# Row 0's mix products of two features in turn, and the use of feature 1 ahead of the mixes of features 2 and 3

## The chip, the cores and the metric

The kernel is one program on all 8 cores of a Trainium2 chip. Each core works on its own two sequences of 512 tokens and 256 channels and no core talks to another. The metric is the device time of the slowest core, in microseconds. TensorE is written PE below where it stands in rows, VectorE DVE, ScalarE ACT, GpSimd POOL.

## What is computed

A block of three layers with residuals: a linear attention with data-dependent mixing and decay (A), a mixture of 16 experts plus 2 shared ones (FFN), a delta rule attention (B), and the FFN again. The part that matters here is the head of layer A. For each of the four features f = 0 to 3 (decay w, key k, value v, receptance r):

```python
xx  = pad(x)[:, :-1] - x                       # the token before, less this one
m   = tanh((x + xx * maa_x) @ maa_w1)          # [T, 4 * 32]
mix = m[:, 32*f:32*f+32] @ maa_w2[f]           # [T, 256], contraction over 32 only
xf  = x + xx * (maa_f + mix)
w = time_decay + tanh(xw @ decay_w1) @ decay_w2;   rates = exp(mean of w over each head)
k, v, r = xk @ Wk, xv @ Wv, xr @ Wr
```

The rates give the decays between tokens; scores of r and k times these decays, times v, plus a state carried from 64 to 64 tokens, give the output of layer A.

Beside that the kernel brings the FFN's float32 weights into pairs of float16 numbers (a high and a low part). For that it needs each expert's norm: squares of all gate weights and up weights, their sums over columns, a root, a maximum over partitions, then factors with which the weights are scaled.

## The kernel before

Each of the two sequences of a core is a "row" in the code: row 0 and row 1. All layers of row 0 and row 1 are laid over each other. What stands when on an engine is set by a list written out by hand, `SCHEDULE_1` for the first half of the program: a name such as `mix.0.2` is stage `mix`, row 0, feature 2. `follow` walks through that list on each engine, and where the engine has a function of that name it issues its instructions. So every engine has the same order of stages, in strict order, and semaphores hold them together.

Outputs of TensorE go to a ring of three PSUM banks (`Ring`). `fills` says which fills a stage makes and in which order. The n-th fill takes bank n mod 3 and waits until the fill three before it has been emptied (`take`). Whoever reads a fill waits for the count of fills so far (`wait_fill`).

The stages of the head of row 0, with lines of the kernel before:

- `mix_in.0` turns x (PE L750), ACT copies it to `xt` (L941), DVE makes `xx` (L1132) and the first mixed input (L1135); `mix_first.0` is PE L758 and ACT's tanh into `tm` (L945).
- `mix.0.f` on PE (L765): two matmuls, one for each half of the 256 channels, `W2[32f:32f+32]` by `TM[32f:32f+32]`, contraction 32, in row group f of the array (`tile_position`). DVE drains each half (L1145), both into `XF[f % 2]`, then adds x to both halves at once (L1150) and raises `mixed`.
- `use.0.0` is PE L775 and ACT's tanh into `dt` (L954). `use.0.1` and `use.0.2` are the keys and values, 8 matmuls each (PE L783), copied by ACT (L964). `use.0.3` is PE L790 and ACT L966 (`rT`).
- `decay_rates.0`: PE L799 (DT by DWM), ACT's exp into `we` (L970), then DVE's spread (L1154) and POOL's L1272 from it.
- `squares.0` and `squares.1` on ACT (L913), two halves each, of gate and up; `norms_sum` on PE (L721, 36 matmuls each); `norms_root` DVE L1039 and POOL L1246; `norms_turn` DVE L1044 and PE L728; `norms_max` DVE L1051, L1052 and PE L732; `factors` DVE L1056 to L1064.
- `high.0.0` on ACT: 18 scalings of the gate weights (L921) and a cast (L924). `prep.0`: PE turns the keys (L822).
- `norm_x.1` is the layer norm of row 1, on DVE L258 to L275 with POOL L268.
- `ffn_turn.0` begins the FFN of row 0, PE L329, much later.

The matmuls here are float32, and each leaves two records in the trace, one for each of its two passes.

Of the kernel before, what the change touches and what calls it, by code (L numbers as in the profile page):

```python
# [7 lines left out]
P = 128  # L8
NT = T // P
NH = C // P  # L10
# [30 lines left out]
    spread_next.0.1 high.1.1 inter.0.1 project_y.0.0 mix.1.2 args.0.2 low.1.1.0 norm_y.0.1 turn_y.0.1 down_norms.0
    scores.0.2 down_norms.1 spread_next.0.2 use.1.1 low.1.1.1 intra.0.2 inter.0.2 project_y.0.1 args.0.3 norm_y.0.2
    decay_rates.1 turn_y.0.2 norm_x1.0.0 scores.0.3 down_square project_y.0.2 intra.0.3 norm_x1.0.1 down_most.0
    down_most.1 use.1.2 down_turn down_max rates_first.1 down_root norm_x1.0.2 inter.0.3 down_scale norm_y.0.3
    prep.1 mix.1.3 decays.1 turn_y.0.3 project_y.0.3 down_parts.0 norm_x1.0.3 down_parts.1 args.1.0 use.1.3
    ffn_turn.0 route.0 +1 rank_groups.0 spread_first.1 +1 scores.1.0 +1 products.1 +1 rank_experts.0 args.1.1
    weigh.0 +2 intra.1.0 +4 decayed_first.1 parts.0 spread_next.1.0 +1 inter.1.0 +1 norm_y.1.0 +2 scores.1.1 +1
    turn_y.1.0 +3 spread_next.1.1 +2 intra.1.1 +4 inter.1.1 project_y.1.0 +1 norm_y.1.1 +1 args.1.2 +2 scores.1.2
    turn_y.1.1 +2 intra.1.2 +1 spread_next.1.2 inter.1.2 +1 norm_y.1.2 args.1.3 +3 project_y.1.1 +1 norm_x1.1.0 +2
    turn_y.1.2 +1 scores.1.3 +4 intra.1.3 +1 inter.1.3 +3 project_y.1.2 +4 norm_y.1.3 norm_x1.1.1 +10 turn_y.1.3 +6  # L50
# [1893 lines left out]
```

## Time and profile before

| | us |
|---|---|
| median of 3 runs | 698.86 |
| lowest, highest | 697.61, 762.05 |
| the profiled execution, time | 700.01 |
| its span, core 1, the slowest of 8 | 698.2 |
| spans of the other cores | 687.3 to 693.9 |

The profile is that of core 1 in one execution, whose own time was 700.01; its span, from the first to the last instruction, is 698.2. PE was busy 86% of it, DVE 62%, ACT and POOL 35% each. Times in the rows below count from the start of the span.

### The profile page before, as it was taken

The page shows a single profiled execution, that of the slowest core. Times are in us where ns is not written, and L with a number is a line of the kernel's source. Part 1 is how long each engine was busy: PE and PEld are TensorE (multiplying, and loading weights), DVE is VectorE, ACT ScalarE, POOL GpSimd, SP SyncE. Part 2 cuts the span into 40 slices and gives each one's busy share as a digit, 9 for nine tenths or more (in the row PEclk, how much of TensorE's full clock was granted, in tenths as well). Part 3 has the DMA queues.
Part 4 walks back from the last instruction along what each step waited for, and adds up shares of the span by engine and source line. Part 5 has one row for each costly group of instructions (what it writes and reads, how often), then busy time and mean ns, then how long its engine had stood idle before and what let it go on. Part 6 is the DMA issues. An engine that isn't in the chain of part 4 may idle for free.

```text
span 698.2 us, 11440 instructions; the slowest of 8 cores (687.3 to 698.2 us)
## 1 busy us (share of the span) xinstructions
PE 599.0 (86%) x4526; PEld 373.7 (54%) x4526; DVE 434.3 (62%) x882; ACT 244.9 (35%) x501; POOL 247.8 (35%) x221
## 2 busy tenths in 40 slices
PE   1798886987899999787989979965699999979996
PEld 0274332764456666464545556754476666645654
DVE  3443669887957766466479964489945445773433
ACT  0346832415233323254523315510222222423332
POOL 1042588634335322237543326530102121223232
PEclk9997878987789999989999999985699999999999
DMA  7700003000021012020422020110212110114220
GB/s 215 236 1 0 1 18 118 3 0 1 1 77 32 31 46 61 1 91 13 96 92 73 33 62 6 22 37 1 60 19 92 35 43 32 30 33 120 61 61 31
DMA packets 35783, 34.71 MB, mean 50 GB/s; under 512 B 19601, under 2 KB 25810, under 8 KB 35218
## 3 DMA queue, kind: packets, MB, share of 16 engines
q1 hardware_dynamic: 35730, 33.98, 16.8%
q8 instruction: 36, 0.59, 0.4%
q14 instruction: 17, 0.14, 0.1%
HBM read 30.69 MB, written 3.28 MB: 49 GB/s over the span
## 4 chain that ended last, share of the span: by engine, by line
PE 35%; DVE 9%; DMA 5%; POOL 2%; ACT 2%; issue 2%; SPq 1%; POOLq 0%; DVEq 0%
PE bank L350 13%; PE bank L387 7%; PE bank L1601 2%; PE bank L1585 2%; PE bank L1591 2%; PE bank L1499 2%; PE bank L1571 2%; DMA fb_spread<-fb_weights 2%; PE bank L1547 2%; PE bank L1529 1%; DMA solved<-t_scratch 1%; POOL fb_hp L470 1%; DVE q L1733 1%; DVE fb_h L566 1%; DVE fb_th L557 1%
## 5 line engine op out<-in xcount | busy, mean ns | idle before, releaser
L470 POOL TENSOR_TENSOR fb_hp<-fb_h,fb_hp 128x512 f16<-128x512 f32 x54 | 64.5, 1195 | 165.8 <-ACT fb_hp L459 165.8
L387 PE MATMUL bank<-WD,fb_hp 128*128 128x256 f16 x648 | 80.3, 273 | 8.0 <-POOL fb_hp L470 7.9
L387 PEld LDWEIGHTS bank<-WD,fb_hp 128*128 128x128 f16 x648 | 61.6, 98 | 28.9 <-POOL fb_hp L470 13.7
L557 DVE TENSOR_TENSOR fb_th<-fb_th,fb_spread 128x512 f32<-128x512 f32 x48 | 36.4, 758 | 62.8 <-ACT fb_th L451 50.4
L459 ACT CAST fb_hp<-fb_h 128x512 f16<-128x512 f32 x54 | 33.4, 618 | 87.7 <-DVE fb_h L566 87.6
L350 PE MATMUL bank<-fb_xt,WU 128*128 128x512 f16 x216 | 54.6, 383 | 2.6 <-DVE fb_h L566 2.6
L350 PE MATMUL bank<-fb_xt,WG 128*128 128x512 f16 x216 | 56.0, 390 | 0.1
L451 ACT ACTIVATE fb_th<-bank,FS 128x512 f32<-128x512 f32 x54 | 37.1, 687 | 45.0 <-PE bank L350 45.0
L566 DVE SCALAR_TENSOR_TENSOR fb_h<-bank,FU,fb_th 128x512 f32<-128x512 f32 x54 | 40.5, 749 | 8.5 <-PE bank L350 3.9
L470 POOL TENSOR_TENSOR gate_down<-gate_down 128x512 f16<-128x512 f32 x18 | 21.3, 1185 | 53.6 <-ACT gate_down L459 53.6
L268 POOL TENSOR_TENSOR ve<-ve,consts 128x1 f32<-128x1 f32 (+1 forms) x20 | 16.0, 800 | 66.2 <-DVE ve L263 63.2
L350 PEld LDWEIGHTS bank<-fb_xt,WU 128*128 128x128 f16 x216 | 20.6, 99 | 27.4 <-DVE fb_h L566 4.0
L1782 DVE TENSOR_TENSOR d_s<-bank,consts 128x256 f32<-128x256 f32 x30 | 12.7, 423 | 31.7 <-PE bank L1601 31.5
L1272 POOL TENSOR_TENSOR wm<-we,consts 128x512 f32<-128x512 f32 x16 | 20.6, 1306 | 31.0 <-ACT we L970 30.9
L350 PEld LDWEIGHTS bank<-fb_xt,WG 128*128 128x128 f16 x216 | 20.9, 100 | 18.6 <-issue 3.0
L387 PE MATMUL bank<-WD,gate_down 128*128 128x256 f16 x216 | 27.7, 278 | 2.3 <-POOL gate_down L470 2.3
L350 PE MATMUL bank<-gate_down,WG 128*128 128x512 f16 x108 | 28.2, 393 | 0.3 <-DVE gate_down L487 0.3
L1571 PE MATMUL bank<-d_s,kbT 128*32 128x128 f32 x128 | 21.7, 296 | 7.7 <-DVE d_s L1782 7.6
L350 PE MATMUL bank<-gate_down,WU 128*128 128x512 f16 x108 | 28.1, 393 | 0.0
L1672 ACT COPY vp<-bank 32x256 f32<-32x256 f32 x32 | 11.6, 363 | 46.0 <-PE bank L1571 45.5
L387 PEld LDWEIGHTS bank<-WD,gate_down 128*128 128x128 f16 x216 | 21.2, 100 | 11.0 <-POOL gate_down L470 4.6
L350 PE MATMUL bank<-qT,WU 128*128 128x512 f16 x108 | 26.3, 379 | 0.1
(321 smaller groups left out, 1286.5 us busy)
## 6 DMA issues: line engine op xcount, KB each, us to landing
fb_spread<-fb_weights SPq DMA_DIRECT2D x48, 256.0 KB, 3.2
up<-fa_weights SPq DMA_DIRECT2D x12, 256.0 KB, 3.2
gate_down<-in_gate SPq DMA_DIRECT2D x1, 2304.0 KB, 15.1
up<-in_up SPq DMA_DIRECT2D x1, 2304.0 KB, 20.7
gate_down<-in_down SPq DMA_DIRECT2D x1, 2304.0 KB, 10.4
X<-in_x SPq DMA_DIRECT2D x2, 512.0 KB, 13.7
WR<-in_w_rkvo SPq DMA_DIRECT2D x1, 1024.0 KB, 7.7
gate_down<-fa_weights SPq DMA_DIRECT2D x4, 256.0 KB, 3.0
```

What stands on the lines that cost most here:

```text
L268: pool.tensor_tensor(ve[row][:, a:b, 1], ve[row][:, a:b, 0], K32["nhalf"][:, 0:b - a], ALU.pow)\
L350: last = pe.matmul(bank[:, :], w[:, pw, a, e * EH:e * EH + EH], self.xt[k][:, px, a, :], start=a == 0 and n == 0, stop=a == NH - 1 and n == 2)
L387: last = pe.matmul((YA, YB)[t // 2][:, (t % 2) * C:(t % 2) * C + C], self.hp[:, e % 2, ph, t * P:t * P + P], WD[:, pw, e, :], start=e == 0 ...
L451: act.activation(self.th[:, :], GB[:, :], ACT.Silu, scale=FS[:, e:e + 1]).then_inc(self.s["tanh"], 1)
L459: act.copy(self.hp[:, e % 2, 0, :], self.h[:, :]).then_inc(self.s["hi"], 1)
L470: eng.tensor_tensor(self.hp[:, e % 2, 1, :], self.h[:, :], self.hp[:, e % 2, 0, :], ALU.subtract)\
L557: dve.tensor_tensor(th, th, self.spread[r % SLOTS], ALU.mult).then_inc(self.s["wd"], 1)
L566: dve.scalar_tensor_tensor(self.h[:, :], UBK[:, :], self.up_factor[:, e:e + 1], th, ALU.mult, ALU.mult).then_inc(self.s["h"], 1)
L1272: pool.tensor_tensor(WM[:, n, :].rearrange("p (h q) -> p h q", q=RQ), WE[row][:, i * RH + 8 * n:i * RH + 8 * n + 8].unsqueeze(2).to_broadc ...
L1499: last = pe.matmul(b[:, :], XT[:, a, i * P:i * P + P], WKV[:, a, :], start=a == 0, stop=a == NH - 1)
L1547: last = pe.matmul(b[32 * (h % 4):32 * (h % 4) + 32, at:at + P], xs[:, 2 * n + j, 32 * h:32 * h + 32], TB[:, 2 * n + j, h, :], start=True, ...
L1571: last = pe.matmul(KS[rows, a * P:a * P + P], KBT[row][:, a, toks], S[:, a, :], start=False, stop=a == NH - 1)
```

## The change

The list: `use.0.1` comes directly behind `use.0.0`, then `mix.0.2` and `mix.0.3` follow each other, and only then `decay_rates.0` and `squares.1`. `mix.0.3` thereby leaves its old place behind `factors`.

The mixes: for row 0 PE issues at `mix.0.0` the four products of features 0 and 1, and at `mix.0.2` those of 2 and 3, in the order half 0 of both features, half 1 of both. `mix.0.1` and `mix.0.3` issue nothing on PE any more. Row 1 stays as it was. `fills` follows, so the fills of the ring come in the new order. DVE still drains feature by feature.

```diff
-    norm_x.0 decay_weights mix_in.0 rates_first.0 mix_first.0 squares.0 mix.0.0 mix.0.1 use.0.0 mix.0.2
-    decay_rates.0 squares.1 use.0.1 norm_x.1 norms_root norms_sum.0 norms_sum.1 prep.0 use.0.2 norms_turn high.0.0
-    norms_max factors mix.0.3 mix_in.1 low.0.0.0 use.0.3 decays.0 spread_first.0 args.0.0 high.0.1 mix_first.1
+    norm_x.0 decay_weights mix_in.0 rates_first.0 mix_first.0 squares.0 mix.0.0 mix.0.1 use.0.0 use.0.1 mix.0.2
+    mix.0.3 decay_rates.0 squares.1 norm_x.1 norms_root norms_sum.0 norms_sum.1 prep.0 use.0.2 norms_turn high.0.0
+    norms_max factors mix_in.1 low.0.0.0 use.0.3 decays.0 spread_first.0 args.0.0 high.0.1 mix_first.1 scores.0.0
...
+            def mix_fills(row, f):
+                if row == 1:
+                    return [("mix", row, f, a) for a in range(NH)]
+                return [("mix", row, g, a) for a in range(NH) for g in (f, f + 1)] if f % 2 == 0 else []
+
...
-                        "mix": [("mix", *n, 0), ("mix", *n, 1)],
+                        "mix": mix_fills(*n) if name == "mix" else [],
...
-                        part = slice(32 * f, 32 * f + 32)
-                        for a in range(NH):
-                            pe.matmul(early(row).take(pe, ("mix", row, f, a))[:, :], W2[part, a * P:a * P + P], TM[part, :],
-                                      start=True, stop=True, tile_position=(32 * f, 0)).then_inc(early(row).filled, 1)
+                        for name, row, g, a in mix_fills(row, f):
+                            part = slice(32 * g, 32 * g + 32)
+                            pe.matmul(early(row).take(pe, (name, row, g, a))[:, :], W2[part, a * P:a * P + P], TM[part, :],
+                                      start=True, stop=True, tile_position=(32 * g, 0)).then_inc(early(row).filled, 1)
```

Lines behind the new function are 5 higher in the kernel after, so L765 there is L770, L799 is L804, L970 is L975, L913 is L918.

PE, from the mixes of features 0 and 1 to the sums of the weights' squares, before (banks 5 to 7 are the ring; one row is one or several matmuls of the program):

```order
L765 MATMUL bank5<-tm,W2 128x512 [waits ring0_emptied,ring2_emptied]
L765 MATMUL bank6<-tm,W2 128x512 [waits ring1_emptied]
L765 MATMUL bank7<-tm,W2 128x512 [waits ring2_emptied]
L765 MATMUL bank5<-tm,W2 128x512 [waits ring0_emptied]
L775 MATMUL bank6<-xf,DW1 64x512 [waits ring1_emptied,loaded_projections,r0_mixed]
L775 MATMUL bank6<-xf,DW1 64x512
L765 MATMUL bank7<-tm,W2 128x512 [waits ring2_emptied]
L765 MATMUL bank5<-tm,W2 128x512 [waits ring0_emptied]
L799 MATMUL bank6<-DWM,dt 128x16 [waits ring1_emptied,decay_weights]
L799 MATMUL bank6<-DWM,dt 128x16 x3
L783 MATMUL bank7<-WR,xf 128x256 [waits ring2_emptied,loaded_projections,r0_mixed]
```

The same place now, behind the mixes of features 0 and 1, whose four rows read as before:

```order
L780 MATMUL bank6<-xf,DW1 64x512 [waits loaded_projections,ring1_emptied,r0_mixed,ring2_emptied]
L780 MATMUL bank6<-xf,DW1 64x512
L788 MATMUL bank7<-WR,xf 128x256 [waits ring2_emptied,loaded_projections,r0_mixed]
L788 MATMUL bank7<-WR,xf 128x256 x3
L788 MATMUL bank5<-WR,xf 128x256 [waits ring0_emptied]
L788 MATMUL bank5<-WR,xf 128x256 x3
L770 MATMUL bank6<-tm,W2 128x512 [waits ring1_emptied,ring2_emptied]
L770 MATMUL bank7<-tm,W2 128x512 [waits ring2_emptied]
L770 MATMUL bank5<-tm,W2 128x512 [waits ring0_emptied]
L770 MATMUL bank6<-tm,W2 128x512 [waits ring1_emptied]
L804 MATMUL bank7<-DWM,dt 128x16 [waits decay_weights,ring1_emptied,ring2_emptied]
L804 MATMUL bank7<-DWM,dt 128x16 x3
```

The keys (L788) have moved ahead of the mixes of 2 and 3, and the decay rates (L804) stand behind all four of these, in bank 7, which the first half of feature 3 has filled before them.

ACT at the same place, before, from the squares of gate to the turned keys:

```order
L913 ACTIVATE WD<-gate_down 128x2304 x2
L954 ACTIVATE dt<-bank 64x512
L970 ACTIVATE we<-bank 128x64
L913 ACTIVATE WD<-up 128x2304 x2
L964 COPY k<-bank 128x512 x2
L985 COPY kT<-bank 128x512 x2
```

And now:

```order
L918 ACTIVATE WD<-gate_down 128x2304 x2
L959 ACTIVATE dt<-bank 64x512
L969 COPY k<-bank 128x512 x2
L975 ACTIVATE we<-bank 128x64
L918 ACTIVATE WD<-up 128x2304 x2
L990 COPY kT<-bank 128x512 x2
```

The two copies of the keys have moved ahead of the exp; the squares of up stand behind the exp, as before.

## Rows read from the trace of the kernel before

**Rows 1.** Spans of the cores and their mean clock.

```profile
core 0: 693.0 us, clock 0.910
core 1: 698.2 us, clock 0.922
```

**Rows 2.** Timelines, core 0 (first, third) and core 1: start, us, what, [idle before]

```profile
53.62 7.29 ACT L921 ACTIVATE gate_down<-gate_down,rs 128x256 f32<-128x256 f32 x18 [5.33 <-DVE FH L1064]
...
58.31 7.29 ACT L921 ACTIVATE gate_down<-gate_down,rs 128x256 f32<-128x256 f32 x18 [5.66 <-DVE FH L1064]
...
164.26 1.07 PE L329 MATMUL bank<-consts,N 128*128 128x128 f32 x8 [0.72 <-issue]
...
168.94 1.07 PE L329 MATMUL bank<-consts,N 128*128 128x128 f32 x8 [0.67 <-issue]
```

**Rows 3.** Windows, core 1: busy us of each engine, granted clock, DMA share, GB/s.

```profile
core 1: us, PE busy (x) PEld busy (x) DVE busy (x) ACT busy (x) POOL busy (x), PEclk, DMA share, GB/s
58.30:75.20 16.90, 14.06 (x47) 7.31 (x45) 9.50 (x7) 16.86 (x36) 7.38 (x4) 0.80 0.00 0
```

**Rows 4.** Timeline of PE, 25 to 60 us.

```profile
25.33 4.98 PE L765 MATMUL bank<-tm,W 32*128 32x512 f32 x8 [0.69 <-ACT tm L945]
31.27 3.67 PE L775 MATMUL bank<-xf,DW 128*64 128x512 f32 x4 [0.97 <-DVE xf L1150]
34.88 3.78 PE L765 MATMUL bank<-tm,W 32*128 32x512 f32 x4
38.58 1.89 PE L799 MATMUL bank<-DWM,dt 128*128 128x16 f32 x8
40.31 5.54 PE L783 MATMUL bank<-WR,xf 128*128 128x256 f32 x16
45.69 1.94 PE L721 MATMUL bank<-one,WD 128*128 128x1 bf16 x72
47.49 1.08 PE L822 MATMUL bank<-consts,k 128*128 128x128 f32 x8
48.41 3.62 PE L783 MATMUL bank<-WR,xf 128*128 128x256 f32 x16
54.71 0.37 PE L728 MATMUL bank<-consts,norm 128*36 128x128 f32 x1 [2.69 <-DVE norm L1044]
...
56.35 3.77 PE L765 MATMUL bank<-tm,W 32*128 32x512 f32 x4
```

**Rows 5.** Timeline of POOL, the powers of the norms.

```profile
47.95 6.39 POOL L1246 TENSOR_TENSOR rnorm<-norm,consts 128x18 f32<-128x18 f32 x2 [3.46 <-DVE norm L1039]
```

**Rows 6.** Timeline of DVE, 27 to 48 us.

```profile
27.43 0.75 DVE L1145 SCALAR_TENSOR_TENSOR xf<-bank,MAA,xx 128x512 f32<-128x512 f32 x1 [5.30 <-PE bank L765]
...
31.14 1.40 DVE L1145 SCALAR_TENSOR_TENSOR xf<-bank,MAA,xx 128x512 f32<-128x512 f32 x2
...
44.53 1.38 DVE L275 TENSOR_SCALAR N<-X,mv,ve 128x256 f32<-128x256 f32 x4 [1.13 <-POOL ve L268]
47.67 0.20 DVE L1039 TENSOR_SCALAR norm<-bank 128x36 f32<-128x36 f32 x1 [1.76 <-PE bank L721]
```

**Rows 7.** Timeline of ACT, 40 to 45 us.

```profile
40.51 0.22 ACT L970 ACTIVATE we<-bank 128x64 f32<-128x64 f32 x1 [4.93 <-PE bank L799]
40.63 4.13 ACT L913 ACTIVATE WD<-up 128x2304 bf16<-128x2304 f32 x2
```

**Rows 8.** Timeline of PE, cut to 40.2 to 43.8 us.

```profile
40.31 3.76 PE L783 MATMUL bank<-WR,xf 128*128 128x256 f32 x8
```

**Rows 9.** Windows of core 1: PE alone (three rows), then all engines.

```profile
51.90:54.70 2.80, 0.12 (x1) 0.93 0.00 0
54.70:64.20 9.50, 8.52 (x18) 0.50 0.00 0
64.60:69.20 4.60, 4.60 (x26) 1.00 0.00 0
...
76.00:110.00 34.00, 31.89 (x215) 15.01 (x216) 21.57 (x31) 18.93 (x42) 24.17 (x15) 0.77 0.21 64
```

More of the change, by code:

```diff
@@ L35 @@
 SCHEDULE_1 = """
-    norm_x.0 decay_weights mix_in.0 rates_first.0 mix_first.0 squares.0 mix.0.0 mix.0.1 use.0.0 mix.0.2
-    decay_rates.0 squares.1 use.0.1 norm_x.1 norms_root norms_sum.0 norms_sum.1 prep.0 use.0.2 norms_turn high.0.0
-    norms_max factors mix.0.3 mix_in.1 low.0.0.0 use.0.3 decays.0 spread_first.0 args.0.0 high.0.1 mix_first.1
-    scores.0.0 intra.0.0 products.0 decayed_first.0 inter.0.0 low.0.0.1 norm_y.0.0 high.1.0 args.0.1 mix.1.0
-    spread_next.0.0 turn_y.0.0 low.0.1.0 low.0.1.1 low.1.0.0 mix.1.1 scores.0.1 use.1.0 intra.0.1 low.1.0.1
@@ L41 @@
[L41 to L50, printed above, removed]
@@ L51 @@
-    norm_x1.1.2 +4 project_y.1.3 +11 norm_x1.1.3 +26 ffn_out.0
+    norm_x.0 decay_weights mix_in.0 rates_first.0 mix_first.0 squares.0 mix.0.0 mix.0.1 use.0.0 use.0.1 mix.0.2
+    mix.0.3 decay_rates.0 squares.1 norm_x.1 norms_root norms_sum.0 norms_sum.1 prep.0 use.0.2 norms_turn high.0.0
+    norms_max factors mix_in.1 low.0.0.0 use.0.3 decays.0 spread_first.0 args.0.0 high.0.1 mix_first.1 scores.0.0
+    intra.0.0 products.0 decayed_first.0 inter.0.0 low.0.0.1 norm_y.0.0 high.1.0 args.0.1 mix.1.0 spread_next.0.0
@@ new lines @@
+    turn_y.0.0 low.0.1.0 low.0.1.1 low.1.0.0 mix.1.1 scores.0.1 use.1.0 intra.0.1 low.1.0.1 spread_next.0.1 high.1.1
+    inter.0.1 project_y.0.0 mix.1.2 args.0.2 low.1.1.0 norm_y.0.1 turn_y.0.1 down_norms.0 scores.0.2 down_norms.1
+    spread_next.0.2 use.1.1 low.1.1.1 intra.0.2 inter.0.2 project_y.0.1 args.0.3 norm_y.0.2 decay_rates.1 turn_y.0.2
+    norm_x1.0.0 scores.0.3 down_square project_y.0.2 intra.0.3 norm_x1.0.1 down_most.0 down_most.1 use.1.2 down_turn
+    down_max rates_first.1 down_root norm_x1.0.2 inter.0.3 down_scale norm_y.0.3 prep.1 mix.1.3 decays.1 turn_y.0.3
@@ new lines @@
+    project_y.0.3 down_parts.0 norm_x1.0.3 down_parts.1 args.1.0 use.1.3 ffn_turn.0 route.0 +1 rank_groups.0
+    spread_first.1 +1 scores.1.0 +1 products.1 +1 rank_experts.0 args.1.1 weigh.0 +2 intra.1.0 +4 decayed_first.1
+    parts.0 spread_next.1.0 +1 inter.1.0 +1 norm_y.1.0 +2 scores.1.1 +1 turn_y.1.0 +3 spread_next.1.1 +2 intra.1.1
+    +4 inter.1.1 project_y.1.0 +1 norm_y.1.1 +1 args.1.2 +2 scores.1.2 turn_y.1.1 +2 intra.1.2 +1 spread_next.1.2
+    inter.1.2 +1 norm_y.1.2 args.1.3 +3 project_y.1.1 +1 norm_x1.1.0 +2 turn_y.1.2 +1 scores.1.3 +4 intra.1.3 +1
@@ L52 @@
+    inter.1.3 +3 project_y.1.2 +4 norm_y.1.3 norm_x1.1.1 +10 turn_y.1.3 +6 norm_x1.1.2 +4 project_y.1.3 +11
+    norm_x1.1.3 +26 ffn_out.0
 """
```

## The prediction

> **What bounds the kernel now.** I read in this order: the spans of the cores, then the timelines of the first 75 us engine by engine (the change lies wholly there), then one mark 110 us later on two cores. The page's chain of waits is no help, since what it lists lies far behind the change.
>
> The slowest core is core 1, 5.2 us behind core 0 [rows 1]. The reader should see where that comes from. ScalarE begins to scale the gate weights (`high.0.0`, L921) at 58.31 on core 1 and at 53.62 on core 0, 4.69 apart; TensorE begins `ffn_turn.0` (L329) at 168.94 and 164.26, 4.68 apart [rows 2]. A head start of 4.7 us at L921 is thus still 4.7 us at L329 and about 5 at the end. Whatever L921 loses, the kernel loses.
>
> Why that is so: from L921 on, ScalarE is busy 16.86 of 16.9 us [rows 3], in the order scale, cast, `xt` of row 1, `rT` of row 0, and all later work of row 0 hangs on these. So what decides is when L921 can start. It waits for the table of weight norms. Backwards on core 1: VectorE's factors, TensorE's turn of the norms L728 at 54.71 [rows 4], GpSimd's powers L1246, 6.39 us from 47.95 [rows 5], VectorE's L1039 at 47.67 [rows 6], TensorE's 72 column sums L721 from 45.69 [rows 4], and these need the squares of `up`, L913 on ScalarE. ScalarE works in its written order and starts these squares at 40.63, just after the exp of row 0's decay rates, L970 at 40.51 [rows 7]. The exp needs `decay_rates.0` on TensorE, L799 at 38.58 [rows 4]. I call the start of the exp e; e is 40.51 now.
>
> **The change part by part.** No instruction is added or removed. Three things move.
>
> *1. The four mixes of features 0 and 1 in turn.* Today the order is 0/half 0, 0/half 1, 1/half 0, 1/half 1. They take 4.98 us for 8 records (each float32 matmul makes two passes), while the two mixes of feature 2 alone, one row group, take 3.78 for 4 records [rows 4]. Eight in a row would be near 7.5, so two row groups already overlap. The last of the four is besides held by its bank: VectorE must empty it first, with L1145 at 27.43 for 0.75, done 28.2 [rows 6]. This holds in either order. I cost the reordering at 0. From below it could give one pass of two, 0.9 us (3.78/4); from above 0. One side effect: the ring of three banks now gives `use.0.0` (L775) the bank of feature 1's first half. VectorE empties that one in the first half of L1145 at 31.14, done 31.9 [rows 6]; L775 now starts at 31.27 [rows 4]. Cost +0.6.
>
> *2. `use.0.1` (keys, L783) before the mixes of 2 and 3.* TensorE is free from L775 at 31.9+3.6 = 35.5. The first eight key records took 3.76, where sixteen of the same shape took 3.62 from 48.41 on [rows 4, 8]: TensorE ran at its lower level (1.2 GHz) until about 44, though the clock column shows nothing for that time. Sixteen slow ones are 16 x 0.43 = 6.9, so the mixes of 2 and 3 start at 42.4 instead of 34.88.
>
> *3. `decay_rates.0` after all four mixes.* This is the expensive one. L799 no longer follows the mixes of 2 alone. Its bank was last that of feature 3's first half, which VectorE empties only after it has taken both halves of feature 2 and done their sum L1150. The same sequence stands in today's trace for features 0 and 1: mixes start 25.33, third drain over 31.14+0.75 = 31.89 [rows 4, 6], that is 6.56. So L799 starts at 42.4+6.56 = 49.0; up to 0.9 earlier if the clock rises near 44 as now. From L799 to the exp it is 1.93 at the low level [rows 4, 7], about 1.1 at the full one. So e lies between 49.2 and 50.9; I take 50.1, 9.6 later. Queued behind the exp on ScalarE are the squares of `up`; behind the same result stand GpSimd's rates and VectorE's spread L1154, and behind that row 1's norm. The copies of the keys, which move ahead of the exp, do not help, as nobody is waiting for them there.
>
> *Down the chain.* Squares over at e+4.25 = 54.35 (two of L913, 4.13, after a gap of 0.12 [rows 7]). 36 of the 72 sums are left then: 1.0 (half of 1.94 [rows 4]) to 1.9 if slow, 55.4 to 56.3. VectorE is ready for L1039 at e+5.40 = 55.5, as L275 ends at 44.53+1.38 now [rows 6]. So L1039 comes at about 56.0, +8.3. It is less than e loses, since today the sums wait for the keys on TensorE (40.31+5.54), which is gone. By the powers L728 would come at 54.71+8.3 = 63.0.
>
> Here a new wait is possible. On TensorE the turn L728 stands behind the transposes of the keys L822 (1.08) and the values L783 (3.62) [rows 4]. Today these end at 52.0, well ahead. Now they start only at 56.3. At the full level they end at 61.0 and are hidden. At the low level they take 1.7+6.9 and end at 64.9. Which one? Today TensorE idled from 51.9 to 54.7 and was granted 0.50 from 54.7 to 64.2 though it was then busy for 8.5 of 9.5 us [rows 9]. In the changed kernel it has nothing from about 51.2 (rates, first 36 sums) to 54.4, as long a gap, so I take the low level until about 64: L728 at 64.5, +9.8.
>
> The Trainium skill says the same in "TensorE: Matmul & The Clock Gate", section "Why this matters for your kernels": idle gaps between bursts of matmuls drop the clock to half, and sustained work brings it back. By that rule the price is +9.8, without it +8.3; the trace agrees (0.50 behind a gap of 2.8).
>
> *What is gained.* Mixes 3 leave the stretch behind the norms (3.77 at 56.35 [rows 4]) and two pairs run side by side, 5.0 for four instead of 3.78+3.77: 2.6 us less of TensorE. But in that stretch L921 to `rT` on ScalarE is the bound, and TensorE's R products would be early, not late. Gain 0.
>
> The same skill in "TensorEngine Tiling (Array Packing)", section "Tiling Modes", says that different tiles load and multiply in parallel, which speaks for the change. By it TensorE saves up to half of the mixes; the sum of the time stays as it is, because no pair of mixes ends the wait for L921.
>
> **Sum.** The profiled execution took 700.01 with a span of 698.2. 700.0 + 9.8 = 709.8. It stood 1.15 above the median of the runs shown, 698.86. So 708.7.
>
> **The rivals.**
> (a) *Hidden.* The delay of e is absorbed: 698.9, give or take 3. For: VectorE and GpSimd have idle time to 58 us. Against: cores 0 and 1 show no absorption in 110 us. It would need ScalarE to square `up` before the exp, and its order forbids that.
> (b) *TensorE was the bound from 56 to 67 us.* Then taking 3.77 of mixes out brings L790 and `rT` forward: 698.9 - 3.8 = 695. For: TensorE is busy 14.06 of 16.9 there. Against: ScalarE is busy 16.86 of them [rows 3].
> (c) *No low level.* TensorE stays at the full level over the gap, the values are hidden: 698.9+8.3 = 707.2. With the drain of feature 3 also early (e 49.2): 706.3.
> (d) *Slower beyond the forecast.* The stretch behind L921 loses clock. The mechanism: TensorE has the R products done early, then idles until ScalarE arrives, and row 0's scores come at the low level. For: gaps and low level go together all over this stretch; from 76 to 110 TensorE was granted 0.77 on average, 15.6 of 34 us at the low level [rows 9]. Against: from 64.6 to 69.2, with work at hand, it had the full one [rows 9]. If the mean fell to 0.65, 8.2 us more would be at the low level, and where TensorE is the bound half of them is lost: 4.1 more, 712.8, and 714 if all of its part were the bound. It decides where that mean is under 0.65.
>
> **How the numbers follow.** Forecast, +9.8 with (c) in its range: 0.74. (a) 0.09, (b) 0.07, (d) 0.10. The unknowns of the forecast are e (49.2 to 50.9), the sums (1.0 or 1.9) and the level (63.0 or 64.9 for L728), in sum +7.5 to +11.5; which core ends last moves by its own gaps in the clock, as the 5.2 between cores 0 and 1 shows, some 2 us more either way. Range 703.5 to 714: it leaves out (a), (b) and the tail of (d). Faster or slower by over 2%, about what a measurement of this kernel can tell from no change, are 684.9 and 712.8. Slower by over 2%: (d) and a little of the forecast, 0.11. Faster: 0.02. Within: 0.87.
>
> **What would show it.** Right: in the new profile the mixes of 0 and 1 still take about 5.0; the exp starts near 50 and the squares of `up` right behind; GpSimd's powers near 56.3; the turn of the norms at 63 to 65, right behind the values; L921's successor at 66.6 to 68.5; `ffn_turn.0` 8 to 10 later than 168.94; the span up by the same. Wrong: powers near 56 but `ffn_turn.0` less than 5 later (something absorbs), or the exp before 46 (the bank of feature 3 is not what it waits for).

## The result, and the profile of the kernel after

The changed kernel takes 700.13 us in the median beside 697.42 for the kernel before on the same chip: a ratio of 1.0046, interval 1.0028 to 1.0065. That ratio makes it 3.2 us slower. The forecast was 708.7, 9.8 slower, with a range from 703.5 to 714. Medians hold all executions and ratios only those in which no core was held at a lower clock than the others; the profiled execution of the kernel after, 713.83, had cores 0 and 1 held so, which is why its rows are read on core 2, and on the chip of `e9` to `e12` most executions were of that kind, which leaves their ratios wide or missing.

The first view is the spans of the cores:

```profile
core 0: 712.0 us, clock 0.882
core 1: 705.4 us, clock 0.879
core 2: 690.6 us, clock 0.921
```

The timeline of PE on core 2, which answers to [rows 4]. Lines behind the new function are 5 higher: L770 is the mixes, L788 keys and values, L804 the decay rates, L726 the column sums, L733 the turn of the norms.

```profile
21.47 4.98 PE L770 MATMUL bank<-tm,W 32*128 32x512 f32 x8 [0.69 <-ACT tm L950]
28.17 3.65 PE L780 MATMUL bank<-xf,DW 128*64 128x512 f32 x4 [1.72 <-DVE xf L1150]
31.74 4.14 PE L788 MATMUL bank<-WR,xf 128*128 128x256 f32 x16
35.82 3.15 PE L770 MATMUL bank<-tm,W 32*128 32x512 f32 x8
40.68 1.86 PE L804 MATMUL bank<-DWM,dt 128*128 128x16 f32 x8 [1.71 <-DVE xf L1150]
...
46.97 1.10 PE L726 MATMUL bank<-one,WD 128*128 128x1 bf16 x36 [3.49 <-ACT WD L918]
47.93 1.95 PE L827 MATMUL bank<-consts,k 128*128 128x128 f32 x8
49.67 5.32 PE L788 MATMUL bank<-WR,xf 128*128 128x256 f32 x16
55.16 0.27 PE L733 MATMUL bank<-consts,norm 128*36 128x128 f32 x1 [0.16 <-DVE norm L1049]
```

The mixes of 2 and 3 start 14.35 us behind the first mix; the forecast had 42.4 - 25.33 = 17.1. Sixteen keys took 4.14 us, not 6.9, and the four mixes behind them 3.15 where the first four took 4.98: TensorE was at its upper level almost from the first key on. Windows of the same core (us, PE busy, granted clock, DMA share, GB/s) show where it fell:

```profile
32.70:39.40 6.70, 6.22 (x23) 1.00 0.00 0
39.50:53.10 13.60, 8.93 (x97) 0.50 0.01 2
```

It fell just behind the four mixes, in the idle time of 1.71 us ahead of L804, and so before the gap of 3.49 us began. The decay rates took 1.86, where `e2` below has 1.07, and the values 5.32. The turn starts 0.17 behind the values.

The timelines of ACT, POOL and DVE on the same core, which answer to [rows 7], [rows 5] and [rows 6]:

```profile
42.58 0.23 ACT L975 ACTIVATE we<-bank 128x64 f32<-128x64 f32 x1 [6.07 <-PE bank L804]
42.70 4.13 ACT L918 ACTIVATE WD<-up 128x2304 bf16<-128x2304 f32 x2
...
58.43 7.30 ACT L926 ACTIVATE gate_down<-gate_down,rs 128x256 f32<-128x256 f32 x18 [2.81 <-DVE FH L1069]
```

```profile
48.38 6.40 POOL L1251 TENSOR_TENSOR rnorm<-norm,consts 128x18 f32<-128x18 f32 x2 [1.82 <-DVE norm L1044]
```

```profile
37.05 1.54 DVE L1150 SCALAR_TENSOR_TENSOR xf<-bank,MAA,xx 128x512 f32<-128x512 f32 x2 [7.04 <-PE bank L770]
38.69 1.23 DVE L1155 TENSOR_TENSOR xf<-xf,xt 128x1024 f32<-128x1024 f32 x1
39.83 1.41 DVE L1150 SCALAR_TENSOR_TENSOR xf<-bank,MAA,xx 128x512 f32<-128x512 f32 x2
41.34 1.23 DVE L1155 TENSOR_TENSOR xf<-xf,xt 128x1024 f32<-128x1024 f32 x1
42.84 0.70 DVE L1159 COPY N<-we 128x1024 f32<-128x1024 f32 x1 [0.27 <-ACT we L975]
...
46.60 1.38 DVE L275 TENSOR_SCALAR N<-X,mv,ve 128x256 f32<-128x256 f32 x4 [1.13 <-POOL ve L268]
48.11 0.20 DVE L1044 TENSOR_SCALAR norm<-bank 128x36 f32<-128x36 f32 x1
```

The exp starts 21.11 us behind the first mix; on core 1 before it was 15.18 [rows 4, 7]. L1044 starts at 48.11, when two things have just ended: the last sums on PE (46.97 + 1.10 = 48.07) and row 1's norm on DVE (46.60 + 1.38 = 47.98). The row names no releaser, and either would have held it. The forecast had put both behind the exp alone.

Since cores start their work up to some us apart, I compare marks counted from each core's own first mix, as means over the eight cores of one profiled execution each. The columns are the starts of the exp; of the root (L1039 before, L1044 after); of `high.0.0` (L921, L926); of the first product of scores on VectorE (L1169, L1174); of row 0's first, third and last `project_y` on VectorE (L1226, L1231); and of `ffn_turn.0` (L329). The other kernels of the study stand in it too; their ratios are with the experiments.

```
                        exp   root  high  score y0    y2     y3     ffn_turn
before                  14.5  21.7  32.3  53.9  86.5  112.7  135.9  143.0
after                   20.3  25.8  36.1  56.0  86.8  113.6  138.6  145.9
e1_turn_only            14.2  21.2  31.6  53.2  85.4  112.1  136.0  143.4
e2_move_only            17.4  25.7  36.1  55.9  86.8  113.1  138.8  146.0
e3_rates_behind_keys    14.9  26.0  36.6  56.5  87.3  113.9  139.1  146.2
e4_norm1_ahead          20.4  25.9  36.3  56.1  87.0  113.5  138.4  145.6
e5_double_squares       13.8  23.5  33.8  55.4  87.4  114.4  139.5  146.7
e6_keys_first           15.9  22.8  33.2  54.7  86.5  112.7  138.6  145.8
e7_both_ahead           14.3  20.8  31.1  51.0  83.0  109.1  135.3  142.4
e8_sums_first           11.7  18.5  34.2  54.1  85.4  112.0  137.1  144.3
e9_both_unpaired        13.8  20.6  30.9  50.7  82.6  109.7  134.7  142.0
e10_y_ahead             14.1  21.0  31.3  51.1  83.0  110.6  132.1  144.4
e11_before_y_ahead      14.0  20.8  31.2  52.9  85.4  111.9  133.8  146.0
e12_filler              14.3  20.9  31.2  51.0  83.1  109.9  132.9  140.2
e13_filler_again        14.3  21.2  31.5  51.3  83.2  109.5  131.0  138.2
e14_unpaired_filler     13.4  20.0  30.3  50.1  82.0  108.1  129.5  136.7
e15_after_filler        20.6  26.2  36.5  56.3  87.2  113.8  135.5  142.6
e16_before_filler       14.2  21.3  31.8  53.5  85.9  112.2  133.6  140.7
```

After less before: exp +5.8, root +4.1, high +3.8, score +2.1, y0 +0.3, y2 +0.9, y3 +2.7, ffn_turn +2.9, and the time +3.2. The delay is not carried one to one: it is made, all but lost, and made again.

Two cautions on this table. First, its means mix two kinds of cores, and how many there are of each differs from one execution to the next. In the kernel before the first four mixes took 4.98 us on five cores, whose exp starts at 15.2, and 3.1 to 3.6 on three, whose exp starts at 13.4. In after it is four cores (exp at 20.7 to 21.5) and four (19.2 to 19.7). Cores of like kind give +5.9 to +6.0 for the exp and +4.2 to +4.6 for the root, so the large steps stand, but a difference of some tenths between two rows is not to be read. Second, the marks end at `ffn_turn.0`, and from there to the end lie 525 us more, which I did not follow. `e8` is 1.3 later than before at that mark and 3.8 in the time by its ratio; `e16` is 2.3 earlier there and not faster in the time. A step at the marks is thus shown to within about 3 us of the time at best.

### The profile page after: what moved, and what is told of

It reads as the page before. It is cut to its first block, busy times and chain, and to the rows that moved or that the text cites. A ratio compares the mean times of both kernels' runs of the same rounds, so it can differ in the third digit from the quotient of the medians.

```text
span 712.0 us, 11440 instructions; the slowest of 8 cores (690.2 to 712.0 us)
## 1 busy us (share of the span) xinstructions
PE 611.1 (86%) x4526; PEld 379.7 (53%) x4526; DVE 430.5 (60%) x882; ACT 245.5 (34%) x501; POOL 246.9 (35%) x221
## 4 chain that ended last, share of the span: by engine, by line
PE 34%; DVE 10%; POOL 3%; DMA 3%; issue 2%; ACT 2%; SPq 1%; POOLq 0%; DVEq 0%
PE bank L350 14%; PE bank L387 7%; PE bank L1606 2%; PE bank L1596 2%; PE bank L1590 2%; PE bank L1504 2%; PE bank L1576 2%; POOL fb_hp L470 1%; PE bank L1552 1%; DVE q L1738 1%; DMA solved<-t_scratch 1%; PE bank L1534 1%; POOL ss L1829 1%; DVE fb_h L566 1%; DVE inverses L1741 1%
## 5 line engine op out<-in xcount | busy, mean ns | idle before, releaser
L387 PEld LDWEIGHTS bank<-WD,fb_hp 128*128 128x128 f16 x648 | 61.8, 98 | 27.7 <-POOL fb_hp L470 12.3
L268 POOL TENSOR_TENSOR ve<-ve,consts 128x1 f32<-128x1 f32 (+1 forms) x20 | 15.5, 775 | 71.8 <-DVE ve L263 71.6
L350 PEld LDWEIGHTS bank<-fb_xt,WU 128*128 128x128 f16 x216 | 20.8, 100 | 26.0 <-issue 3.5
L387 PE MATMUL bank<-WD,gate_down 128*128 128x256 f16 x216 | 32.4, 308 | 2.3 <-POOL gate_down L470 2.3
L350 PE MATMUL bank<-gate_down,WG 128*128 128x512 f16 x108 | 32.0, 434 | 0.0
L350 PE MATMUL bank<-gate_down,WU 128*128 128x512 f16 x108 | 32.0, 435 | 0.0
L387 PEld LDWEIGHTS bank<-WD,gate_down 128*128 128x128 f16 x216 | 23.2, 109 | 13.9 <-issue 5.2
L1576 PE MATMUL bank<-d_s,kbT 128*32 128x128 f32 x128 | 20.3, 283 | 9.6 <-DVE d_s L1787 9.5
L545 DVE SCALAR_TENSOR_TENSOR gate_down<-gate_down,bank 128x512 f32<-128x512 f32 x18 | 12.4, 687 | 25.4 <-ACT gate_down L453 25.1
L1677 ACT COPY vp<-bank 32x256 f32<-32x256 f32 x32 | 11.6, 362 | 45.3 <-PE bank L1576 44.8
```

What stands on the lines that cost most here:

```text
L268: pool.tensor_tensor(ve[row][:, a:b, 1], ve[row][:, a:b, 0], K32["nhalf"][:, 0:b - a], ALU.pow)\
L350: last = pe.matmul(bank[:, :], w[:, pw, a, e * EH:e * EH + EH], self.xt[k][:, px, a, :], start=a == 0 and n == 0, stop=a == NH - 1 and n == 2)
L387: last = pe.matmul((YA, YB)[t // 2][:, (t % 2) * C:(t % 2) * C + C], self.hp[:, e % 2, ph, t * P:t * P + P], WD[:, pw, e, :], start=e == 0 ...
L1576: last = pe.matmul(KS[rows, a * P:a * P + P], KBT[row][:, a, toks], S[:, a, :], start=False, stop=a == NH - 1)
```

## The experiments

The theory was that the late exp makes the kernel slower. Its rivals were that VectorE's place in the list does it, that the products in turn do something, and that later stretches change the sum.

**Which part of the change.** `e1_turn_only` keeps the list of before and issues only features 0 and 1 in turn; `e2_move_only` has the new list and issues feature by feature.

`e1` against before, with the loop over `mix_fills` of the kernel after:

```diff
-                        "mix": [("mix", *n, 0), ("mix", *n, 1)],
+                        "mix": mix_fills(*n) if name == "mix" else [],
...
+                if row == 1 or f > 1:
+                    return [("mix", row, f, a) for a in range(NH)]
+                return [("mix", row, g, a) for a in range(NH) for g in (0, 1)] if f == 0 else []
```

`e2` against after:

```diff
-                if row == 1:
-                    return [("mix", row, f, a) for a in range(NH)]
-                return [("mix", row, g, a) for a in range(NH) for g in (f, f + 1)] if f % 2 == 0 else []
+                return [("mix", row, f, a) for a in range(NH)]
```

> The list of before, and only the four mixes of row 0's features 0 and 1 in turn. Mine (late exp): the pairs cost nothing but the bank of use.0.0, 0.75 us of wait on VectorE's third drain, so the exp of the rates comes 0.7 later after the first mix than before (mean of the cores 14.5), and the time rises by 0.7 (0.1%). Rival (the order in two row groups itself costs, by its semaphores or by what it does to the clock): the exp 2 to 3 later and the time up by 2 to 3, most of what the whole change costs (3.2).

> The list of after, but the mixes of row 0 feature by feature as before. Mine: the exp is late because of the list, so the time is at least that of after, 1.0046 of before, and up to 1.5 us more, since four mixes in a row take longer than two pairs; exp 20 to 22 after the first mix. Rival (pairs cost): near before, under 1.002.

`e1`: 0.9998 (0.9969 to 1.0027). On five of its cores the exp starts 0.7 later than on cores of like kind before (15.9 for 15.2, 14.1 for 13.4), as expected; on the other three, at 11.8 to 13.7, TensorE was already at its upper level for part of feature 2's mixes and for the rates, which pulls the mean down to 14.2. `e2`: 1.0037 (1.0013 to 1.0061), with the exp at 17.4 and not at the 20 to 22 expected. The list does it. The timeline of PE of `e2`, core 2, against the one of after: here the four products of features 2 and 3 are issued feature by feature.

```profile
21.95 4.98 PE L768 MATMUL bank<-tm,W 32*128 32x512 f32 x8 [0.69 <-ACT tm L948]
...
36.03 3.15 PE L768 MATMUL bank<-tm,W 32*128 32x512 f32 x8
```

Both times are those of the kernel with the products in turn, 4.98 and 3.15, to the hundredth. One reason is the bank that the prediction named: the fourth product waits for VectorE's first drain. The first three end 1.98 us after the start in both orders, and then come these rows, of after and of `e2`:

```profile
37.85 0.29 PEld L770 LDWEIGHTS bank<-tm,W 32*128 32x128 f32 x2 [0.88 <-DVE xf L1150]
```

```profile
38.06 0.29 PEld L768 LDWEIGHTS bank<-tm,W 32*128 32x128 f32 x2 [0.88 <-DVE xf L1148]
```

Core 0 of `e2` then shows the second wait alone. PE first, then ACT, then DVE:

```profile
34.25 3.15 PE L768 MATMUL bank<-tm,W 32*128 32x512 f32 x8
37.34 1.07 PE L802 MATMUL bank<-DWM,dt 128*128 128x16 f32 x8
...
42.83 1.10 PE L724 MATMUL bank<-one,WD 128*128 128x1 bf16 x36 [3.49 <-ACT WD L916]
```

```profile
38.44 0.22 ACT L973 ACTIVATE we<-bank 128x64 f32<-128x64 f32 x1 [3.50 <-PE bank L802]
38.56 4.13 ACT L916 ACTIVATE WD<-up 128x2304 bf16<-128x2304 f32 x2
```

```profile
35.48 1.54 DVE L1148 SCALAR_TENSOR_TENSOR xf<-bank,MAA,xx 128x512 f32<-128x512 f32 x2 [6.75 <-PE bank L768]
...
45.53 1.38 DVE L275 TENSOR_SCALAR N<-X,mv,ve 128x256 f32<-128x256 f32 x4 [1.13 <-POOL ve L268]
46.83 0.19 DVE L1042 TENSOR_SCALAR norm<-bank 128x36 f32<-128x36 f32 x1
```

The squares end at 38.56 + 4.13 = 42.69 and the sums at 42.83 + 1.10 = 43.93; L1042 waits another 2.9 us for its turn on VectorE, which has been at the drains, the spread and row 1's norm since 35.48. In the means the exp is 2.9 earlier than after (17.4 for 20.3), the root 0.1. Most of the 2.9 comes from the ring: feature by feature, the decay rates get the bank of feature 2's second half, which is free sooner, and L802 follows the mixes without idle time and at the upper level (1.07 us for 1.86); `use.0.0` too has its bank 0.75 sooner. So the products in turn do delay the exp in the new list, and VectorE hides it.

**Undoing either wait, then both.** `e3` puts the decay rates and the squares back ahead of the mixes. `e4` puts row 1's norm ahead of them, and behind it `rates_first.0`, taken from the head of the list. `e7` does both.

The list after is the line with the minus; the lines with a plus are those of `e3`, `e4` and `e7`, in this order.

```diff
-    use.0.0 use.0.1 mix.0.2 mix.0.3 decay_rates.0 squares.1 norm_x.1
+    use.0.0 use.0.1 decay_rates.0 squares.1 mix.0.2 mix.0.3 norm_x.1
+    use.0.0 use.0.1 norm_x.1 rates_first.0 mix.0.2 mix.0.3 decay_rates.0 squares.1
+    use.0.0 use.0.1 norm_x.1 rates_first.0 decay_rates.0 squares.1 mix.0.2 mix.0.3
```

> The kernel after, with decay_rates.0 and squares.1 moved ahead of mix.0.2, right behind the keys. All times from the first mix, mean of the cores. S, the prediction's own cause (the squares of up behind the late exp set the norms): exp near 15 instead of 20.3, root of the norms back to 21.7 or 22, ratio to before at most 1.001. V, new after the run with the mixes unpaired, where the exp came at 17.4 and the root still at 25.7: VectorE's order sets it, row 1's norm stands behind the drains of all four mixes. Then the exp comes early and the root stays at 25.5 to 27; ratio 1.004 to 1.006.

> The kernel after, with row 1's norm (norm_x.1) ahead of mix.0.2 on VectorE and GpSimd, and the first rates of row 0 behind it on GpSimd; the exp stays late. S: root as after, 25.8, ratio 1.004 to 1.005. V alone: root down by 3 or more. If both bind at the same moment in the kernel after: root as after.

> Both moves together: row 1's norm and then the rates and squares ahead of the mixes of features 2 and 3. S alone and V alone each give what their single move gave. If both bind: exp near 15, VectorE through with the drains at 22, root near 22 instead of 25.8, ratio 0.999 to 1.001, which neither single move reaches.

`e3`: 1.0054 (1.0034 to 1.0073), exp 14.9 but root 26.0. `e4`: 1.0051 (1.0032 to 1.0070), exp 20.4, root 25.9. `e7`: 1.0000 (0.9979 to 1.0022), exp 14.3, root 20.8. Each alone gives back nothing of the root, both give back 5.0. On DVE of `e7`, core 2, the norm ends long before the root, and only the last drain and its sum stand between (the column sums on PE end at 43.7):

```profile
34.73 1.38 DVE L274 TENSOR_SCALAR N<-X,mv,ve 128x256 f32<-128x256 f32 x4 [1.13 <-POOL ve L267]
...
43.66 1.23 DVE L1154 TENSOR_TENSOR xf<-xf,xt 128x1024 f32<-128x1024 f32 x1
44.80 0.19 DVE L1043 TENSOR_SCALAR norm<-bank 128x36 f32<-128x36 f32 x1
```

**The price of a delay alone.** `e5` is the kernel before with the squares of `up` made twice on ScalarE: 4.1 us more between exp and sums, nothing moved. `e6` is the kernel before with only `use.0.1` moved ahead of `mix.0.2`.

`e5`:

```diff
+                        if m == 1:
+                            for a in range(NH):
+                                act.activation(SQ16[:, m, a, :], (G32, U32v)[m][:, a, :], ACT.Square).then_inc(w["again"], 1)
+                            act.wait_ge(w["again"], NH)
```

`e6`:

```diff
-    use.0.0 mix.0.2 decay_rates.0 squares.1 use.0.1 norm_x.1
+    use.0.0 use.0.1 mix.0.2 decay_rates.0 squares.1 norm_x.1
```

> The kernel before, with ScalarE's squares of up made twice (same result), 4.1 us more on ScalarE ahead of the norms. TensorE's keys hide part: on core 1 the squares end at 44.76 and TensorE is free for the sums at 45.69, so about 3.2 to 3.7 should arrive at the root of the norms. If a delay there is carried to the end one to one: +3.4 us, 1.005. If the stretch behind absorbs: under +1.5, 1.002.

> The list of before, but the keys (use.0.1) ahead of mix.0.2; the rates stay behind mix.0.2 and mix.0.3 in its old place; no pairs. Mine: the exp waits only for keys and two mixes, 17 after the first mix (before 14.5, after 20.3); squares of up and row 1's norm follow, so the root of the norms comes 0.5 to 1.5 later than before (21.7) and the time rises by about 1 (0.15%). Rival (keys ahead of the mixes is the costly part): the full 0.46%.

`e5`: 1.0043 (1.0013 to 1.0073), 3.0 us. The root comes 1.8 later in the means, with more cores of the early kind in this execution, and about 2.5 later on cores of like kind (24.8 for 22.3). That is under the 3.2 to 3.7 expected. But `ffn_turn.0` comes 3.7 later. So a delay can grow as well as shrink. `e6`: 1.0024 (1.0003 to 1.0046), exp 15.9 for the 17 expected, root +1.1, `ffn_turn.0` +2.8; the interval reaches from below the 0.15% that I expected up to the rival's 0.46%, so it does not decide between them.

**The sums ahead of the mixes.** `e8` has the squares, row 1's norm, the sums and the root ahead of the mixes of 2 and 3 (these lines stand in place of `use.0.0` to `high.0.0` of after).

```diff
+    use.0.0 decay_rates.0 squares.1 use.0.1 norm_x.1 norms_sum.0 norms_sum.1
+    norms_root mix.0.2 mix.0.3 prep.0 use.0.2 norms_turn high.0.0
```

> A list made from both theories: use.0.0, decay_rates.0, squares.1, keys, norm_x.1, both norms_sum, norms_root, and only then the mixes of 2 and 3, which VectorE drains while GpSimd works 6.4 us on the powers. Exp near 11.5, root near 18 (before 21.7, after 25.8). The turn of the norms follows 7.0 later, or behind the values on TensorE, up to 3 late. If what is won at the root is carried to the end: 1.5 to 3.5 us faster than before, ratio 0.995 to 0.998. If the clock or a stretch behind takes it back: 1.000.

It measured 1.0055 (1.0026 to 1.0083), slower and not faster. The root is 3.2 earlier than before, as expected, and `high` 1.9 later. PE and POOL of core 2:

```profile
48.73 4.79 PE L788 MATMUL bank<-WR,xf 128*128 128x256 f32 x16
53.35 0.27 PE L733 MATMUL bank<-consts,norm 128*36 128x128 f32 x1
```

```profile
40.93 6.39 POOL L1251 TENSOR_TENSOR rnorm<-norm,consts 128x18 f32<-128x18 f32 x2 [1.76 <-DVE norm L1044]
```

The powers are over at 47.32, and the turn waits for the values until 53.35: the wait that I forecast for the changed kernel exists, and here it decides when `high` starts. It does not explain all of the time: `ffn_turn.0` is only 1.3 later than before, and where the other 2.5 us of the 3.8 are lost stays open.

**The later stretches.** `e7` leads the kernel before by 2.9 us at the first scores and 3.5 at y0, and by 0.6 at y3. The loss is in one stretch, y2 to y3. PE in windows from the third to the last `project_y` of row 0, core 2 of four kernels (us, PE busy, granted clock, DMA share, GB/s), first before:

```profile
134.26:157.21 22.95, 18.73 (x141) 0.81 0.01 1
```

```profile
136.01:160.75 24.74, 20.52 (x141) 0.76 0.00 1
```

```profile
133.09:159.25 26.16, 21.98 (x142) 0.69 0.00 1
```

```profile
133.99:155.39 21.40, 19.16 (x154) 0.91 0.01 2
```

The second is after, the third `e7`, the fourth `e13`, described below. The same 141 or 142 records of work take 22.95 us at a mean grant of 0.81 and 26.16 at 0.69. Inside it, PE of `e7`:

```profile
142.99 0.27 PE L741 MATMUL bank<-consts,dm 128*1 128x128 f32 x1 [2.40 <-DVE dm L1082]
...
147.51 3.78 PE L769 MATMUL bank<-tm,W 32*128 32x512 f32 x4
...
152.13 3.52 PE L817 MATMUL bank<-consts,N 128*128 128x2 f32 x16
```

Behind a gap of 2.40 us everything up to the small turns runs at the lower level. The gap alone does not do it, for the kernel before has it too. Its core 2, and then its core 3:

```profile
144.16 0.27 PE L737 MATMUL bank<-consts,dm 128*1 128x128 f32 x1 [2.40 <-DVE dm L1078]
...
148.65 1.99 PE L765 MATMUL bank<-tm,W 32*128 32x512 f32 x4
```

```profile
146.78 0.27 PE L737 MATMUL bank<-consts,dm 128*1 128x128 f32 x1 [2.40 <-DVE dm L1078]
...
149.87 3.78 PE L765 MATMUL bank<-tm,W 32*128 32x512 f32 x4
```

So in one and the same kernel the level is back in time for the mix on seven cores, whose stretch takes 22.9 to 23.0 us with about 8.5 of them low, and it is not on core 3, whose stretch takes 24.7 with 12.0 low. In `e7` it is not back on any of the eight, 26.2 us with 15.5 to 16.0 low. What decides between the two is not shown. I tested the level itself by filling the gap: twelve products of constants, 512 columns each, into a bank that is free and whose contents nobody reads, ahead of the wait of `down_turn`. `e12` and, again on another chip, `e13` do it in `e7`; `e15` in the kernel after, `e16` in the kernel before. `e9` is `e7` with feature by feature products, and `e14` is `e9` with the filler.

```diff
+                        pe.wait_ge(w["rs"], 1)
+                        for _ in range(12):
+                            pe.matmul(YA[:, :], identb[:, :], K16["forbid"][:, :], start=True, stop=True)
                         pe.wait_ge(w["turn"], 2)
```

> e7 with 12 matmuls of 512 columns on TensorE (bfloat16, result unused) in its idle stretch ahead of down_turn, 2.6 us where it waits for VectorE anyway. Clock theory: e7 won 3 us up to row 0's third project_y and lost them before the fourth, as TensorE stood at its low level for 15.8 of 26.2 us there (before: 9.0 of 23.2). With the filler the low level falls to 9 or less and the stretch to 23: ratio 0.996. Rival (VectorE or a DMA is what bounds that stretch): no change, 1.000.

> e12 once more, unchanged: its trace had the stretch between row 0's third and fourth project_y at 23.0 with 5.0 at the low level, but the chip was held down in most executions of it and of the kernel before. Clock theory: ratio 0.995 to 0.998. Rival (what is won there is lost again further on): 1.000.

> The kernel after with the same 12 matmuls. If its stretch between the third and fourth project_y (25.0, 12.9 at the low level) loses 1.8 us to the clock against before (23.2, 9.0), the filler brings it to 23 and the ratio from 1.0046 to about 1.002. What is left then is the late start of the scaling. Rival (the loss is all from the late start): 1.0046 stays.

> The kernel before with the same 12 matmuls, as control: its stretch is at 23.2 with 9.0 low already, so at most 0.5 us is won, ratio 0.999 to 1.000. If it falls as far as e13 does, the two moves of e7 have no part in the gain.

`e12`: 0.9885 (0.9749 to 1.0020), undecided. `e13`: 0.9949 (0.9926 to 0.9972), 691.77 us beside 695.85. Its PE timeline at the same place:

```profile
141.33 2.75 PE L742 MATMUL bank<-consts 128*128 128x512 bf16 x12
143.92 0.27 PE L744 MATMUL bank<-consts,dm 128*1 128x128 f32 x1
...
146.91 1.98 PE L772 MATMUL bank<-tm,W 32*128 32x512 f32 x4
...
149.31 1.90 PE L820 MATMUL bank<-consts,N 128*128 128x2 f32 x16
```

The mix that took 3.78 takes 1.98, and the 16 small turns 1.90 for 3.52. The stretch falls from 26.16 to 21.40. `e15`: 1.0011 (0.9989 to 1.0034), beside 1.0046 (1.0028 to 1.0065) for the same kernel without the filler; these two intervals still overlap, by 0.0006. `e16`, the control: 1.0012 (0.9995 to 1.0029). Its stretch falls from 23.2 to 21.4 in the means, where I had expected 0.5 at most, and `ffn_turn.0` comes 2.3 earlier than before in the trace, but the time does not fall. So the stretch takes 21.4 to 21.7 in all three lists with the filler, and by the ratios, which were measured on different chips, the filler gives 3.6 us of 697 in `e7` (0.0051), 2.4 in after (0.0035), and nothing in before. Only in `e7` do the intervals with and without it lie apart. Why none is left in before stays open.

> The list with both moves (e7), but the mixes of row 0 feature by feature. If the pairs buy TensorE nothing and only lend use.0.0 a bank that VectorE frees later: use.0.0 0.75 earlier, root of the norms 0.5 to 1 earlier, time like e7 or 0.7 less (0.999). If the pairs are worth their 2 us on TensorE: root 1 to 2 later, 1.002.

> e13 with the mixes of row 0 feature by feature. Pairs worthless: 0 to 0.7 us below e13, 0.994 to 0.998. Pairs worth their time on TensorE: 1 us or more above e13.

`e9`: 0.9951 (0.9871 to 1.0031), undecided. `e14`: 0.9928 (0.9901 to 0.9954), 690.91 us beside 695.85, the fastest of the study and faster than both kernels, with a list of its own and without any product in turn. Whether it is faster than `e13` is not shown: the intervals overlap. But by the medians it is 0.9 us faster, and not 1 us or more slower, as it would be if the products in turn were worth their time.

**Another way out of the same stretch.** `e10` puts row 0's last turn and `project_y` ahead of `decays.1` in `e7`, `e11` the same in before.

```diff
-    prep.1 mix.1.3 decays.1 turn_y.0.3 project_y.0.3 down_parts.0
+    prep.1 mix.1.3 turn_y.0.3 project_y.0.3 decays.1 down_parts.0
```

> e7 with turn_y.0.3 and project_y.0.3 ahead of decays.1, so that row 0's last block does not stand behind 24 small matmuls of row 1. If TensorE's order and level cause the loss in that stretch: the fourth project_y 3 to 4 earlier, ratio 0.995 to 0.997. If row 1's path then becomes the bound: 0.999 to 1.001.

> The kernel before with the same swap (turn_y.0.3 and project_y.0.3 ahead of decays.1) and nothing else: the control for e10. There TensorE comes to row 0's turn only 1.5 us late, so it gains 0 to 1.5 us, ratio 0.998 to 1.000; what e10 has beyond that is won by the two moves.

`e10`: 1.0000 (0.9879 to 1.0120). `e11` has no ratio; its median was 726.29 beside 723.75. The time decides nothing, but the traces show where the gain goes. The fourth `project_y` comes 3.2 earlier in `e10` than in `e7`, as expected. But in the means over the cores y3 to `ffn_turn.0` takes 12.2 to 12.3 us in both instead of the 7.2 to 7.4 of all the others, 8 to 9 of them at the lower level. PE of `e10`, core 2, where `decays.1` now stands behind the projection:

```profile
152.52 2.04 PE L901 MATMUL bank<-WR,yT 128*128 128x256 f32 x4 [0.99 <-ACT yT L1023]
...
155.11 3.52 PE L816 MATMUL bank<-consts,N 128*128 128x2 f32 x16
```

The 16 small turns still take 3.52. The swap only moved the slow work to the other side of y3.

## Why the prediction was wrong, point by point

**What bounds the kernel: only half right.** The chain from the exp over the squares, sums, root, powers and turn to `high.0.0` is the one that moved, and `high.0.0` moved by 3.8 us. But "whatever L921 loses, the kernel loses" rested on two cores of one execution [rows 2], and it fell. From L921 to L329 both took 110.6 us, in one and the same order of work, which says little of an order that changes. And 2.2 of their 4.69 us were there before any of this: core 0 starts its first mix at 23.16, core 1 at 25.33. After loses 3.8 at `high` and 2.1 at the first scores; `e5` loses 1.5 at `high` and 3.7 at `ffn_turn.0`.

**Step 1, the products in turn at 0: right.** `e1` measured 0.9998, and `e2` and after have the same 4.98 and 3.15 us for four mixes, with the fourth held by its bank in both orders, as the prediction said. The side effect of +0.6 is there as well: on cores of like kind `use.0.0` starts 0.75 us later behind the first mix than before (6.70 for 5.95, 4.91 for 4.16). The rule of the Trainium skill that I had set against it, "TensorEngine Tiling (Array Packing)", section "Tiling Modes", that different tiles load and multiply in parallel, agrees with the trace: two mixes of one row group take 1.98 us at the upper level (`e13`), and so do the first three of two row groups; all four take 3.15, with the wait for a bank in it, and not 3.96. But the kernel before had this already.

**Step 2, the keys at the low level: wrong, 2.8 us too much.** I read the level of core 1 of before, where two mixes and the decay rates, 3.78 and 1.89 us at the low level [rows 4], stand between `use.0.0` and the keys. I carried it to an order in which the keys come directly behind `use.0.0`. They took 4.14 instead of 6.9. The eight cores of after took 3.77 to 4.53, those of before 5.03 to 6.69. `e7` has the same order there and 4.01 on core 2.

**Step 3, the exp at +9.6: wrong in size, +5.8 by the means.** On core 2 the sum from the first mix to the exp is 21.11 where the forecast had 50.1 - 25.33 = 24.8. The keys are 2.8 of the difference. Mixes to decay rates took 40.68 - 35.82 = 4.86 where I had 6.56, 1.7 less, and decay rates to exp 1.90 where I had 1.1, 0.8 more. The cause that I gave, that L804 waits for its bank, agrees with the row, which starts behind L1150 with an idle time of 1.71, and with `e2`, where the bank is another and the idle time is gone.

**Down the chain, the root at +8.3: +4.1, and its cause was incomplete.** From exp to root it was 5.5, near the 5.9 of the forecast, and "less than e loses" held. But the exp is not the only thing that holds the root. Moving `mix.0.3` ahead of `norm_x.1` put two more drains and a sum ahead of row 1's norm on VectorE. I counted the 5.40 us from exp to VectorE's readiness, and it is 5.40 on core 2 of after too (42.58 to 47.98). But I took it as following from the exp alone; it follows from the drains as well. `e3` and `e4` show that neither cure works alone, `e7` that both together give back all of it. By the forecast `e3` would have given back everything.

**The turn behind the values, +1.5 more: wrong, it cost nothing.** The low level was there (values 5.32 us for 3.62 in [rows 4]), but it had begun at about 39.5, ahead of the gap that I had counted on, and it ended near 53.1, inside the values. I had all of the transposes and values low, 8.6 us; they took 54.99 - 47.93 = 7.1. So on core 2 the values ended at 49.67 + 5.32 = 54.99, next to the powers at 48.38 + 6.40 = 54.78. In the means root to high is 10.3 in after beside 10.6 before, so nothing was lost. `e8` shows the wait at its full size. The rule of the Trainium skill that I cited, "TensorE: Matmul & The Clock Gate", section "Why this matters for your kernels", that idle gaps halve the clock and sustained work brings it back, agrees with both traces in kind: the level fell in the gap before L728 in the kernel before (0.50 from 54.7 on, [rows 9]) and in the 1.71 us idle ahead of L804 in after, and it rose during the keys in both. The forecast used the fall and not the return: on core 2 of after the return came about 1 us into the keys, and so they were fast. Why it came earlier there than in the kernel before, where it came at about 44 and 3.7 us into them, is argued from the order of the products and not tested by itself.

**The gain of moving `mix.0.3`, 0: wrong, 1.8 us.** From high to the first scores it is 21.5 to 21.7 us in the six kernels with `mix.0.3` in its old place (before, `e1`, `e5`, `e6`, `e11`, `e16`), and 19.8 or 19.9 in all the others of the table. I took ScalarE, busy 16.86 of 16.9 us [rows 3], as the proof that TensorE is not waited for. But the first scores come at 58.31 + 21.6 = 79.9, 4.7 us behind that window, and nothing in it says who is waited for there. Rival (b), that 3.77 us of mixes less on TensorE bring the work forward, had the sign; the size was half of it. That no other part of the moves gives these 1.8 us is read from the comparison of kernels; `mix.0.3` was not moved alone.

**The carry to the end, one to one: wrong.** Two stretches changed with TensorE's level. First scores to y0 takes 32.5 us before and 30.8 after (low level 11.6 and 6.8 us of it), y2 to y3 23.2 and 25.0 (9.0 and 12.9). Together with 0.5 between y0 and y2 they take the delay from +2.1 over +0.3 to +2.7. `e13` and `e15` show by the filler that the second is the clock, and core 3 of before shows it beside its neighbours; the first is only read from traces.

**What was luck.** The forecast missed the time by 9.8 - 3.2 = 6.6 us. Of these 6.0 are there at `high` (+9.8 forecast, +3.8 measured). Behind it the forecast had nothing more and the sum is only 0.6 less, but that is no merit of the carry: 3.5 us are gained on the way to y0 and 2.6 lost again up to `ffn_turn.0`, and these all but cancel.

**The rivals.** (c), no low level, would have given 707.2 or 706.3; (a), hidden, 698.9 give or take 3. The result of 700.13 lies under the range and within the 3 us of (a), but not by its mechanism: nothing absorbs the delay of the exp ahead of `high`, and the squares still stand behind the exp. What takes part of it back is the stretch behind `high`, as (b) had it in kind, and a gain in clock up to y0. (d), more time at the low level behind `high`, is in `e7` and in after for the stretch y2 to y3 (12.9 us for 9.0), but not in the sum of after. Of the signs of being wrong one came, `ffn_turn.0` less than 5 later, though with the powers at 26.9 behind the first mix and not at the 31.0 of the forecast.

## What to carry to other kernels

Before a delay is put on one wait, list every engine that the waiting instruction's own queue puts ahead of it after the move: here the exp and VectorE's order were tied, and undoing one gave nothing. Do not take the duration of a matmul from a place with other neighbours; here 16 keys took 4.14 us in one place and 5.54 in the other, by TensorE's level. And carry a gain or loss down only stretch by stretch: in `e7` a lead of 2.9 us was down to 0.6 about 80 us later, and one filled gap brought it back.
